# Top search on the PSUM row sums instead of an ACT copy, with the instruction orders of ACT, POOL and DVE laid anew, in a two-layer graph convolution

### What does this kernel compute?

```python
h = jnp.maximum(_layernorm(x, axis=-1), 0.0)          # over the 1024 nodes
fv = h.sum over the 256 rows / 256                     # one value per node
sim = outer(fv, fv) / norm(fv)**2
_, idx = top_k(sim, 9); idx = idx[..., 1:]             # 8 neighbours per node
A = symmetric 0/1 matrix of these, with ones on the diagonal
g = relu((A / deg) @ (h.T @ adj.T + b1))
g = (A / deg) @ (g @ adj.T + b2)
out = x + g.T
```

### What was edited?

DVE's first search and its `match_replace` read `ps_fv`; the ACT copy and its semaphore are gone; the count reads `ps_fv`, behind DVE's third step of the same search, and PE's next sums wait for the count. The rest of the diff is orders; the bodies below are cut to what is spoken of.

```diff
-            def copy_sums(s, off):
-                    act.wait_ge(q["fv_ready"], s.pair(off, plus=1))
-                    nc.scalar.activation(sim[0:2, 0:N], ps_fv[0:2, :], ACT.Copy).then_inc(q["fv_copied"], 1)
             def count_positive(s, off):
-                    act.wait_ge(q["fv_copied"], s.pair(off, plus=1))
-                    nc.scalar.activation(sign_of[0:2, :], sim[0:2, 0:N], ACT.Sign,
+                    act.wait_ge(q["top_steps"], s.pair(off, 5, 3))
+                    if s.has(off - 4, B):
+                        act.wait_ge(q["flags_ready"], s.pair(off - 4, plus=1))
+                    nc.scalar.activation(sign_of[0:2, :], ps_fv[0:2, :], ACT.Sign,
...
 ACT, pair
-                count_positive(s, 0)
+                relu_tops(s, 0)
+                relu_tops(s, 1)
                 high_r(s, 0, 0)
-                relu_tops(s, 0)
-                copy_sums(s, 2)
-                relu_tops(s, 1)
                 high_r(s, 0, 1)
+                fix_cols(s, 0)
+                norm_h(s, 4, 0)
                 relu_half(s, 1, 0)
-                norm_h(s, 4, 0)
                 high_r(s, 1, 0)
+                norm_h(s, 4, 1)
                 relu_half(s, 1, 1)
-                norm_h(s, 4, 1)
-                fix_cols(s, 0)
+                high_h(s, 4, 0)
                 fix_cols(s, 1)
-                high_h(s, 4, 0)
+                high_r(s, 1, 1)
                 high_h(s, 4, 1)
-                high_r(s, 1, 1)
+                count_positive(s, 2)
...
 DVE, the search
-                    hold("fv_copied", s.pair(off, plus=1))
-                    nc.vector.max(top1[0:2], sim[0:2, 0:N]).then_inc(q["top_steps"], 1)
+                    hold("fv_ready", s.pair(off, plus=1))
+                    nc.vector.max(top1[0:2], ps_fv[0:2, :]).then_inc(q["top_steps"], 1)
...
-                    nc.vector.match_replace(out=sim_rest[0:2], in_to_replace=drop1[0:2], in_values=sim[0:2],
+                    nc.vector.match_replace(out=sim_rest[0:2, 0:N], in_to_replace=drop1[0:2], in_values=ps_fv[0:2, :],
...
 DVE, opening
                 first_variance(0)
+                first_shift(0)
                 bn(zero, 5, 0)
-                first_shift(0)
                 bn(zero, 5, 1)
                 bn_end(zero, 5)
-                first_variance(1)
                 first_low(0, 0)
                 first_high(0, 1)
+                first_variance(1)
+                bn(one, 4, 0)
                 first_shift(1)
...
-                low_r(two, 0, 0)
                 top_first(two, 2)
...
                 top_find(two, 2)
                 low_r(two, 0, 0)
-                top_first(two, 2)
...
+                top_clamp(two, 2)
                 low_r(two, 0, 1)
...
 DVE, pair
+                low_r(s, -1, 1)
                 bn(s, 4, 1)
                 sum_top(s, 0)
                 out_half(s, -2, 1)
                 bn_end(s, 4)
-                low_r(s, -1, 1)
+                copy_delta(s, 0)
                 small_vectors(s, 0)
                 low_h(s, 2, 1)
                 low_h(s, 3, 0)
+                least_flag(s)
                 sum_low(s, 2)
-                copy_delta(s, 0)
                 bn(s, 5, 0)
                 bn(s, 5, 1)
                 sum_low(s, 3)
                 out_half(s, -1, 0)
+                top_first(s, 2)
+                bn_end(s, 5)
+                top_drop(s, 2)
+                variance(s, 4)
+                top_rest(s, 2)
+                fix(s, 0)
+                shift(s, 4)
+                out_half(s, -1, 1)
+                top_next(s, 2)
                 low_r(s, 0, 0)
-                bn_end(s, 5)
-                top_first(s, 2)
-                variance(s, 4)
-                top_drop(s, 2)
-                out_half(s, -1, 1)
-                top_rest(s, 2)
-                shift(s, 4)
-                least_flag(s)
-                top_next(s, 2)
-                fix(s, 0)
                 top_find(s, 2)
                 low_r(s, 0, 1)
                 top_clamp(s, 2)
                 low_r(s, 1, 0)
                 fix(s, 1)
+                last_delta(s)
                 out_first(s)
                 bn(s, 6, 0)
-                last_delta(s)
...
 PE
-                    pe.wait_ge(q["fv_copied"], s.pair(off - 2, plus=1))
+                    pe.wait_ge(q["signed"], s.pair(off - 2, plus=1))
```

More of the change, by code:

```diff
@@ L172, in gnn_kernel @@
         names = """bn_done aggr_done first_eps first_pow first_ready eps_ready pow_ready coef_ready h_made h_hi_ready
-        h_lo_vec h_lo_pool lo_summed fv_ready fv_copied signed
+        h_lo_vec h_lo_pool lo_summed fv_ready signed
         top_steps idx_ready gathered top_summed top_ready bias_ready r8_ready rest_ready delta_ready
@@ L384, in _ @@
         def _(act):
-            def copy_sums(s, off):
-                if s.has(off, B):
-                    act.wait_ge(q["fv_ready"], s.pair(off, plus=1))
-                    if s.has(off - 2, B):
-                        act.wait_ge(q["signed"], s.pair(off - 2, plus=1))
-                    nc.scalar.activation(sim[0:2, 0:N], ps_fv[0:2, :], ACT.Copy).then_inc(q["fv_copied"], 1)
             def count_positive(s, off):
@@ L516, in opening @@
                 high_h(one, 3, 0)
+                act.wait_ge(consts_loaded, 48)
+                nc.scalar.activation(w_hi[:], w_t[:], ACT.Copy).then_inc(w_ready, 1)
                 norm_h(one, 3, 1)
                 high_h(one, 3, 1)
-                act.wait_ge(consts_loaded, 48)
-                nc.scalar.activation(w_hi[:], w_t[:], ACT.Copy).then_inc(w_ready, 1)
-                copy_sums(one, 2)
                 norm_h(two, 2, 0)
@@ L525, in opening @@
                 high_h(two, 2, 1)
-                count_positive(two, 0)
+                count_positive(one, 2)
                 norm_h(two, 3, 0)
@@ L530, in opening @@
                 high_h(two, 3, 1)
+                relu_half(two, 0, 0)
+                relu_tops(two, 0)
                 act.wait_ge(consts_done, 5)
                 small_r8(two, 0)
-                relu_half(two, 0, 0)
-                relu_tops(two, 0)
+                relu_tops(two, 1)
+                relu_half(two, 0, 1)
                 high_r(two, 0, 0)
-                copy_sums(two, 2)
-                relu_half(two, 0, 1)
-                relu_tops(two, 1)
                 high_r(two, 0, 1)
                 relu_half(two, 1, 0)
+                norm_h(two, 4, 0)
                 high_r(two, 1, 0)
                 relu_half(two, 1, 1)
-                norm_h(two, 4, 0)
+                high_h(two, 4, 0)
+                norm_h(two, 4, 1)
                 high_r(two, 1, 1)
-                norm_h(two, 4, 1)
-                high_h(two, 4, 0)
+                fix_cols(two, 0)
+                count_positive(two, 2)
+                fix_cols(two, 1)
                 high_h(two, 4, 1)
-                fix_cols(two, 0)
-                fix_cols(two, 1)
             opening()
@@ L636, in pair @@
                 fix_tops(s, -2)
+                power(s, 4)
                 keep_flag(s, 0)
-                power(s, 4)
                 fix_tops(s, -1)
@@ L645, in opening @@
                 first_power(1)
-                first_power(2)
                 pool.wait_ge(w_ready, 1)
                 nc.gpsimd.tensor_tensor(w_lo[:], w_t[:], w_hi[:].bitcast(F32), ALU.subtract).then_inc(w_ready, 1)
-                first_power(3)
+                first_power(2)
                 pool.wait_ge(q["h_lo_pool"], 2)
                 low_h(two, 2, 0)
+                first_power(3)
                 gather(one, 2)
                 low_h(two, 3, 1)
+                power(two, 4)
                 keep_flag(two, 0)
-                power(two, 4)
                 gather(two, 2)
@@ L917, in opening @@
                 first_variance(0)
+                first_shift(0)
                 bn(zero, 5, 0)
-                first_shift(0)
                 bn(zero, 5, 1)
                 bn_end(zero, 5)
-                first_variance(1)
                 first_low(0, 0)
                 first_high(0, 1)
+                first_variance(1)
+                bn(one, 4, 0)
                 first_shift(1)
-                bn(one, 4, 0)
                 bias_parts()
+                bn(one, 4, 1)
                 first_low(0, 1)
-                bn(one, 4, 1)
                 first_low(1, 0)
+                bn(one, 5, 0)
                 bn_end(one, 4)
+                first_variance(2)
                 first_low(1, 1)
-                first_variance(2)
-                bn(one, 5, 0)
                 bn(one, 5, 1)
@@ L943, in opening @@
                 top_find(one, 2)
+                top_clamp(one, 2)
                 first_shift(3)
-                top_clamp(one, 2)
                 low_h(two, 2, 1)
@@ L948, in opening @@
                 bn(two, 4, 1)
+                bn(two, 5, 0)
+                sum_top(two, 0)
+                bn(two, 5, 1)
+                small_vectors(two, 0)
                 bn_end(two, 4)
-                sum_top(two, 0)
```

(21 more changed lines are left out.)

### What does the profiler show before the change?

One profiled execution on the slowest core, in us unless ns is written; L12 is line 12 of the kernel. 1 busy time (PEld: TensorE's weight loads), 2 busy tenths in 40 slices (PEclk: granted clock), 3 DMA queues, 4 the chain that ended last, 5 costly groups with the idle time before them and its releaser, 6 DMA issues.

```text
span 442.0 us, 7913 instructions
## 1 busy us (share of the span) xinstructions
PE 427.5 (97%) x2022; PEld 342.2 (77%) x2022; DVE 407.8 (92%) x690; ACT 351.7 (80%) x689; POOL 192.2 (43%) x582
## 2 busy tenths in 40 slices
PE   6798999999999999999999999999999999999996
PEld 6386778688787878878787887878788787878884
DVE  6989999999999999999999999999999999878454
ACT  3699978879798897979799797969979796994550
POOL 1243453625545452544554353464445346443112
PEclk9599999999999999999999999999999999999999
DMA  8910025264372627245270725427162632212225
GB/s 318 411 62 2 1 92 195 96 212 170 122 260 95 199 88 285 95 172 208 95 270 28 271 95 205 175 96 283 42 246 92 234 147 96 96 76 116 96 95 195
DMA packets 18346, 67.75 MB, mean 153 GB/s; under 512 B 1424, under 2 KB 1808, under 8 KB 18320
## 3 DMA queue, kind: packets, MB, share of 16 engines
q1 hardware_dynamic: 18320, 67.44, 41.5%
HBM read 33.88 MB, written 33.55 MB: 153 GB/s over the span
## 4 chain that ended last, share of the span: by engine, by line
PE 80%; DVE 9%; DMA 4%; issue 4%; ACT 2%; POOL 0%; DVEq 0%; POOLq 0%; SPq 0%; ACTq 0%
PE ps_main L1032 68%; PE ps_fv L1126 9%; DVE stats L721 3%; PE ps_top L1103 3%; DMA x_sb<-x_in 2%; DMA out<-x_sb 1%; DVE h_lo L809 1%; ACT h_f L413 1%; DVE lo_sum L828 1%; ACT h_hi L423 1%; PE ps_main L1043 1%; PE ps_fv L1032 1%; DVE found L698 1%; DVE sim_rest L687 1%; DVE top L693 1%
## 5 line engine op out<-in xcount | busy, mean ns | idle before, releaser
L472 ACT ACTIVATE r_f<-ps_main,relu_bias 128x1024 f32<-128x1024 f32 x64 | 71.3, 1114 | 51.3 <-PE ps_main L1032 46.1
L573 POOL TENSOR_TENSOR h_lo<-h_f,h_hi 128x1024 fp32r<-128x1024 f32 x30 | 76.6, 2553 | 63.4 <-ACT h_hi L423 63.2
L797 DVE SCALAR_TENSOR_TENSOR x_sb<-ps_main,bias,x_sb 128x1024 f32<-128x1024 f32 x62 | 78.9, 1274 | 7.5 <-PE ps_main L1032 6.1
L413 ACT ACTIVATE h_f<-x_sb,neg_mr,rstd 128x1024 f32<-128x1024 f32 x64 | 78.9, 1235 | 8.2 <-DVE neg_mr L740 8.2
L817 DVE SCALAR_TENSOR_TENSOR r_lo<-r_f,r,r_hi 128x1024 fp32r<-128x1024 f32 x64 | 81.9, 1279 | 0.5 <-ACT r_hi L482 0.3
L721 DVE BATCH_NORM_STATS2 stats<-x_sb 128x6 f32<-128x512 f32 x128 | 79.0, 676 | 2.8 <-DMA x_sb<-x_in 2.8
L1032 PE MATMUL ps_main<-h_hi,w_lo 128*128 128x512 f32 x256 | 80.4, 395 | 0.7 <-DVE x_sb L797 0.7
L1032 PE MATMUL ps_main<-h_hi,w_hi 128*128 128x512 f32 x256 | 79.2, 391 | 0.0
L600 POOL TENSOR_TENSOR cols<-h_hi,h_lo 128x2 f32 x256 | 41.3, 203 | 83.2 <-issue 48.5
L1032 PE MATMUL ps_main<-r_hi,w_lo 128*128 128x512 f32 x248 | 76.9, 391 | 0.0
L1032 PE MATMUL ps_main<-r_hi,w_hi 128*128 128x512 f32 x248 | 76.5, 390 | 0.0
(11 more groups left out here) (79 smaller groups left out, 492.6 us busy)
## 6 DMA issues: line engine op xcount, KB each, us to landing
x_sb<-x_in SPq DMA_DIRECT2D x30, 1024.0 KB, 5.1
out<-x_sb SPq DMA_DIRECT2D x30, 1024.0 KB, 4.3
x_sb<-x_in SPq DMA_DIRECT2D x4, 512.0 KB, 4.8
out<-x_sb SPq DMA_DIRECT2D x3, 512.0 KB, 2.7
out<-x_sb SPq DMA_DIRECT2D x2, 256.0 KB, 3.1
w_t<-w_t_in SPq DMA_DIRECT2D x1, 256.0 KB, 8.2
ident<-ident_in SPq DMA_DIRECT2D x1, 64.0 KB, 16.9
bias<-b_in SPq DMA_DIRECT2D x2, 1.0 KB, 7.8
```

The source lines that it names most:

```text
L413: nc.scalar.activation(h_f[:, bb % HS, c], x_sb[:, bb % XS, c], ACT.Relu, bias=neg_mr[:, g, e, c:c + 1], scale=rstd[:, g, e, c:c + 1], acc ...
L472: nc.scalar.activation(r_f[:, e, m], ps_main[:, m * N:(m + 1) * N], ACT.Relu, bias=relu_bias[:, g, m, e:e + 1], scale=1.0 / DEG ** 2, accu ...
L573: nc.gpsimd.tensor_tensor(h_lo[:, bb % HS, c], h_f[:, bb % HS, c], h_hi[:, bb % HS, c].bitcast(F32), ALU.subtract).then_inc(q["h_lo_pool"], 1)
L797: nc.vector.scalar_tensor_tensor(out=part, in0=half, scalar=bias2[:, m:m + 1], in1=part, op0=ALU.add, op1=ALU.add).then_inc(q["out_done"], 1)
```

### How fast was the old version?

| | |
|---|---|
| time, median of 3 runs | 444.16 us (443.65 to 444.4) |
| the profiled execution: own time, span | 443.83 us, 442.0 us |
| PE busy | 427.5 us, 97% |
| DVE busy | 407.8 us, 92% |
| ACT busy | 351.7 us, 80% |
| POOL busy | 192.2 us, 43% |
| DVE busy from 120 to 360 us | 59.09, 59.53, 59.03 and 59.45 of each 60 us |
| PE busy from 120 to 360 us | 60.00 of each 60 us |
| ACT copy of the row sums, mean of one | 1016 ns |
| ACT count of the positive sums, mean of one | 1040 ns |
| DVE searches over 1024 values, mean of one | 1161 to 1216 ns |

### Did it help?

Change in run time: +1.6%.

| | before | changed |
|---|---|---|
| time, median | 443.9 us (443.38 to 444.4, 4 runs) | 451.06 us (450.89 to 451.59, 4 runs) |
| ratio | | 1.0159 (95% interval 1.0145 to 1.0174) |
| profiled execution: own time, span | 443.83 us, 442.0 us | 451.13 us, 449.3 us |
| start of the first / second small product (`top_product`) | 33.73 / 52.78 us | 36.59 / 58.79 us |
| mean pair, fourth to sixteenth small product | 25.53 us | 25.68 us |

The small product runs once per pair, so its starts are marks of progress. The change is slower by 7.2 us. From the fourth to the sixteenth mark 12 pairs took 411.26 - 104.95 = 306.31 us before and 418.57 - 110.42 = 308.15 us after: 0.153 us more each, which would be 2.3 us if all 15 pairs lost as much. The larger part had been lost earlier: the second mark is already 6.01 us late.

The account below looks back on a forecast made before the run. In steady pairs PE was taken as full (60.00 of 60 us) and DVE nearly so, so order decides. 444.2 + 2.2 (pairs) + 0.8 (opening) = 447.2 us; predicted 447.0 us, range 443.6 to 449.5.

Parts of the forecast that it names:

- ACT's copy lies off the path in the steady pairs, so that its removal gives nothing there.: Steady pairs: PE is busy 60.00 of every 60 us, so removing ACT's copy of 1.02 us per pair gains nothing.
- DVE's search gets no shorter by reading PSUM.: Steady pairs: DVE, busy 59.0 to 59.5 of 60 us, searches no faster when it reads PSUM.
- Putting `low_r(s, -1, 1)` ahead of `out_half(s, -2, 1)` makes PE start `first_product(s, 0, 1)` 0.15 us later in each pair, 2.2 us in all.: Steady pairs: out_half ends near 259.0 instead of 257.80, PE starts at 259.05 instead of 258.91; 15 pairs, about 2.2 us.
- The opening ends 0.8 us later.: Opening: the copy's 1.02 us goes, but later variance, one more statistic before sum_top and later low_r make it end 0.8 us later.
- Within that step, the variance of batch 1 delays the first sums by about 1.7 us.: Opening: the variance of batch 1 is computed later and delays the first sums by about 1.7 us.
- A stall because `low_r(two, 0, 1)` comes behind the whole second search.: Opening: low_r(two, 0, 1) comes behind the whole second search, part of the 0.8 us later end; no size of its own.
- The way to the other side: the shorter search closes the opening's idle time.: Shorter search closes about 1.8 us of opening idle, steady order just in time: 442.4 us; faster by over 0.2%: chance 0.17.

### Why the direction was right and the time was not

The main cause of the 7.2 us is the new order of the opening, 5.95 us: with the old openings and the new pairs the kernel took 445.11 us instead of 451.06. Most of it hangs on one line of POOL's order, `first_power(3)`, which turns the variance of batch 3 into a factor and now stands behind a long POOL operation, `low_h`; with that line alone put back the kernel took 446.21 us. That the change is slower was no luck: with the old openings it still took 445.11 us against 443.83 before, with a mean pair of 25.70 us against 25.53, and the place that was forecast to lose in the pairs does lose.

- **ACT's copy lies off the path in the steady pairs, so that its removal gives nothing there.** Right by the trace of the kernel before, where the copy stood ahead of a wait of ACT for PE (2.99 us in one pair). The copy was not taken out by itself. With all old orders, the copy gone and the count moved to the end of ACT's pair, no steady pair got shorter; they got longer, 26.4 us instead of 25.53, because the count now delayed a `relu_half` that had been just in time. With ACT's new order PE did not wait there (0.90 us from start to start).
- **DVE's search gets no shorter by reading PSUM.** Right: 1167 ns against 1161 for the first step where its neighbours were the same (all old orders), and 1216 in the changed kernel.
- **Putting `low_r(s, -1, 1)` ahead of `out_half(s, -2, 1)` makes PE start `first_product(s, 0, 1)` 0.15 us later in each pair, 2.2 us in all.** Here `low_r` writes the low part of the activations (`r_lo`), and `out_half` reads the products out of PSUM and so frees it for `first_product`. Right in place and size: `out_half` ended at 265.50 us and PE started at 265.55, 0.95 us behind the small product instead of 0.81, and the mean pair grew by 0.153 us, 2.3 us in all. That it was worth nothing to put that line alone back (451.51 us against 451.06) shows how full DVE is: there the operation met POOL's `low_h`, took 1.75 us instead of 1.27, and the mean pair took 25.84 us.
- **The opening ends 0.8 us later.** This is the step that failed. The old openings bring back 5.95 us, and the second small product came 6.01 us later with the change. The prediction summed orders within DVE and took each operation at its usual length; two things were left out. First, POOL's order: `first_power(3)` now stands behind the first `low_h`, so `low_h` no longer waits for DVE's variance of batch 3 (`first_variance(3)`) but runs at the same time. The variance took 1.77 us instead of 0.17 and ended with `low_h`, in the middle of the search that the first small product waits for. The Trainium skill, "SBUF — State Buffer", section "Who interferes with whom", says that VectorE and GpSimd share a pair of ports, and that `tensor_scalar` in a mode using both can be blocked for the whole of a GpSimd instruction; the variance is a `tensor_scalar`, and the trace agrees, with an end at 27.39 us against 27.37 for POOL; which mode it ran in no run shows. Second, the clock: behind the longer gap PE's granted clock fell to half (1.2 GHz) between 38 and 44 us. With the gap filled by dummy matmuls and no other line changed the kernel took 448.41 us, 2.65 less. That includes a second meeting which the lost time brought about: `r_lo` took 3.54 us beside POOL's next `low_h` in the changed kernel and 1.27 us with the gap filled. The Trainium skill, "TensorE: Matmul & The Clock Gate", Part 1, has the clock at one of two levels by how busy the engine has been; the trace shows stretches at 1.00 and at 0.50 and, where it changes, 0.91 and 0.89.
- **Within that step, the variance of batch 1 delays the first sums by about 1.7 us.** The delay was there (the sums of batch 1 started at 19.84 us instead of 18.22, 1.62 later). With the POOL line put back the first small product followed PE's sums without a wait and still came at 34.99 us instead of 33.73, so PE's late start holds it there. But putting the variance of batch 1 back in the changed kernel gained nothing (452.8 us): DVE then met POOL's `w_lo`, and the variance of batch 3 took 2.14 us. What the delay costs by itself stays open.
- **A stall because `low_r(two, 0, 1)` comes behind the whole second search.** It did not show with the whole change, since PE was later still. With the POOL line put back it shows: between the two halves of the matmuls on `r_lo` PE took 1.26 us from start to start in place of 0.45.
- **The way to the other side: the shorter search closes the opening's idle time.** Its mechanism is real and was outweighed. With old orders and the search on PSUM the second small product came 1.26 us earlier than before the change (51.52 us), and with the new pairs and the old openings 0.80 us earlier.

The parts overlap and do not add up exactly. The POOL line (4.85 us) holds the clock's 2.65 us at least in part: with the line put back the granted clock was 1.00 in every stretch from 34 us on, and `r_lo` took 1.27 us. What the remaining lines of the opening cost one by one was not tried.

### What carries over to other kernels?

When orders on one engine are changed, look at what GpSimd and VectorE run at the same moment: a tiny VectorE operation on the critical path can cost as much as the GpSimd operation it meets, and a small producer behind a long GpSimd operation may have been what kept the two apart. Treat a gap of TensorE in the start-up as a risk of several us, not of its own length, because the granted clock can fall behind it; a few dummy matmuls there tell in one run what the clock is worth, with all that its fall brings about. Where an engine is busy 98 to 99% of the time, as DVE here, putting one line back is no test of that line alone: the loss can reappear at the next operation that was just in time.

### What did the runs show of the hardware?

A POOL operation can last far longer than any one DVE operation beside it. In a steady pair after the change the first of POOL's eight `fix_tops` operations, of two values per partition and some 0.19 us elsewhere, lasted 5.77 us within this row of POOL:

```profile
253.43 6.83 POOL L611 TENSOR_TENSOR x_sb<-x_sb,delta 128x2 f32 x8 [1.89 <-DVE x_sb L789]
```

while DVE ran two search steps and three `r_lo` operations of two SBUF inputs, of which the last ended at 257.88 + 1.27 = 259.15 us, 0.05 us before POOL's 259.20. That `r_lo` held it is argued from these times; why it had not ended before the first `r_lo` began at 254.23 the rows do not show:

```profile
254.23 1.25 DVE L809 SCALAR_TENSOR_TENSOR r_lo<-r_f,r,r_hi 128x1024 fp32r<-128x1024 f32 x1
...
256.62 1.25 DVE L809 SCALAR_TENSOR_TENSOR r_lo<-r_f,r,r_hi 128x1024 fp32r<-128x1024 f32 x1
257.88 1.27 DVE L809 SCALAR_TENSOR_TENSOR r_lo<-r_f,r,r_hi 128x1024 fp32r<-128x1024 f32 x1
```

Over the span POOL's `fix_tops` operations show 134.5 us busy, 564 ns in the mean, where a free one takes about 194; before it was 55.0 us and 256 ns. POOL's busy share rose from 43% to 65% without any more work, most of it by this. In the changed kernel the only wait for these operations that the trace shows is 1.1 us of DVE, as before. But they push POOL's `low_h` back: with `low_r` alone put back in DVE's pair, the same row of 6.81 us and the gathers behind it ran up to the `low_h` that then made `r_lo` take 1.75 us. DVE's `out_half` at 264.22 us, with one input in PSUM and one in SBUF, ran its usual 1.28 us under POOL's `low_h` from 263.63 to 266.02.
